# Attention and gating on one core: single VectorE events and quarter-step positions

**Profile.** One profiled execution on the slowest core, in us unless ns is written; L12 is line 12 of the kernel. 1 busy time (PEld: TensorE's weight loads), 2 busy tenths in 40 slices (PEclk: granted clock), 3 DMA queues, 4 the chain that ended last, 5 costly groups with the idle time before them and its releaser, 6 DMA issues.

```text
span 981.4 us, 50638 instructions
## 1 busy us (share of the span) xinstructions
PE 862.4 (88%) x21586; PEld 602.9 (61%) x21587; DVE 787.7 (80%) x2866; ACT 646.5 (66%) x1411; POOL 489.5 (50%) x812
## 2 busy tenths in 40 slices
PE   2788988899999989898999988898999989888892
PEld 1445655566667666666668666666667767565561
DVE  4379888998887789898877788997977788987674
ACT  2543767887767556797767656786776656778850
POOL 5211455665444546665544455664544445646751
PEclk9879999999999999999999999998999999999997
DMA  5221223242212333341212334341221333221031
GB/s 179 85 80 59 78 66 111 94 111 64 74 50 84 103 122 116 103 116 52 78 45 89 95 94 145 105 112 52 69 68 62 101 94 103 89 70 43 8 89 46
DMA packets 92518, 83.50 MB, mean 85 GB/s; under 512 B 17280, under 2 KB 91264, under 8 KB 92288
## 3 DMA queue, kind: packets, MB, share of 16 engines
q1 hardware_dynamic: 92288, 80.21, 25.8%
HBM read 20.65 MB, written 8.39 MB: 30 GB/s over the span
## 4 chain that ended last, share of the span: by engine, by line
PE 61%; DVE 20%; ACT 10%; issue 7%; POOL 1%; DMA 0%; SPq 0%; DVEq 0%; ACTq 0%; POOLq 0%
PE bank L936 11%; PE bank L893 11%; PE bank L789 10%; PE bank L918 9%; DVE bank L1346 7%; PE bank L803 5%; PE bank L773 5%; ACT probs L1046 4%; PE bank L955 3%; DVE attn L1398 2%; PE bank L706 2%; ACT pieces L1007 2%; ACT o_raw L1064 2%; DVE rest L1281 2%; DVE row_max L1346 2%
## 5 line engine op out<-in xcount | busy, mean ns | idle before, releaser
L1046 ACT ACTIVATE probs<-bank 128x384 f32<-128x384 f32 (+1 forms) x1024 | 466.0, 480 | 212.0 <-PE bank L918 205.0
L1346 DVE CUSTOM_DVE_ANT_0 bank<-bank,con 128x288 f32<-128x288 f32 x1024 | 497.4, 519 | 104.1 <-PE bank L893 95.2
L893 PE MATMUL bank<-k_stack,q_stack 96*32 96x288 bf16 x4096 | 322.0, 295 | 32.3 <-DVE row_max L1346 26.5
L918 PE MATMUL bank<-q_stack,k_stack 99*32 99x288 bf16 (+2 forms) x4096 | 316.0, 288 | 12.6 <-ACT probs L1046 10.0
L936 PE MATMUL bank<-probs,v_sb 128*32 128x128 f32 x5888 | 302.4, 276 | 2.0 <-ACT o_raw L1064 1.0
L1145 POOL TENSOR_SCALAR_AFFINE_SELECT probs<-probs 128x512 f32<-128x512 f32 x240 | 156.7, 653 | 228.8 <-ACT probs L1046 227.2
L936 PEld LDWEIGHTS bank<-probs,v_sb 128*32 128x32 f32 x5888 | 184.4, 112 | 40.8 <-issue 9.0
L893 PEld LDWEIGHTS bank<-k_stack,q_stack 96*32 96x32 bf16 x4096 | 119.5, 96 | 126.5 <-DVE row_max L1346 70.1
L1150 POOL TENSOR_SCALAR_AFFINE_SELECT probs<-probs 128x512 f32<-128x512 f32 x240 | 154.4, 643 | 30.2 <-ACT probs L1046 30.2
L789 PE MATMUL bank<-xnT,wqk_sb 128*32 128x256 f32 x2048 | 163.1, 395 | 0.7 <-ACT xnT L989 0.7
L918 PEld LDWEIGHTS bank<-q_stack,k_stack 99*32 99x32 bf16 x4096 | 118.9, 96 | 69.2 <-ACT probs L1046 46.5
(11 more groups left out here) (127 smaller groups left out, 744.8 us busy)
## 6 DMA issues: line engine op xcount, KB each, us to landing
q_stack<-pieces SPq DMA_DIRECT2D x384, 64.0 KB
k_stack<-pieces SPq DMA_DIRECT2D x384, 64.0 KB
x_ring<-in_x SPq DMA_DIRECT2D x28, 512.0 KB, 4.7
out_x<-x_ring SPq DMA_DIRECT2D x16, 512.0 KB, 3.5
attn<-in_x SPq DMA_DIRECT2D x4, 512.0 KB, 6.0
wback_sb<-in_wback SPq DMA_DIRECT2D x8, 256.0 KB, 6.0
q_stack<-neg_max SPq DMA_DIRECT2D x48, 16.0 KB, 2.2
probs<-in_wqk SPq DMA_DIRECT2D x1, 512.0 KB, 5.5
```

Source lines behind the costliest of these rows:

```text
L893: last = pe.matmul(a_ring[i % len(a_ring)][SP * s:SP * (s + 1), 0:WIN], q_stack[g % 2][0:KROWS, h, q:q + SP], k_stack[g % 2][0:KROWS, h, q ...
L918: last = pe.matmul(b_ring[i % len(b_ring)][SP * s:SP * (s + 1), start:final], k_stack[g % 2][0:SROWS, h, WINDOW + P * j + SP * s:WINDOW + ...
L1046: act.activation(probs[:, j % 4, h, c0:c1], b_ring[i % len(b_ring)][:, c0:c1], ACT.Exp, scale=LOGIT_SCALE).then_inc(S["exp_ready"], 1)
L1346: dve.tensor_tensor_reduce(out=a_ring[i % len(a_ring)][:, 0:WIN], in0=a_ring[i % len(a_ring)][:, 0:WIN], in1=mask, scale=1.0, scalar=con[: ...
```

**Old kernel.**

| what | value |
|---|---|
| median of 3 runs | 984.28 us (982.45 to 984.5) |
| the profiled execution's own time | 983.19 us |
| its span | 981.4 us |
| PE busy | 862.4 us, 88% |
| DVE busy | 787.7 us, 80% |
| ACT busy | 646.5 us, 66% |
| POOL busy | 489.5 us, 50% |
| chain that ended last | PE 61%, DVE 20%, ACT 10%, issue 7% |
| mean granted TensorE clock | 0.967 |

**Computes.**

```python
def reference(x, Wq, Wk, Wv, Wo, gate_w, w1, b1, w2, b2):   # x: (4, 2048, 256) float32
    x = x + 0.5 * _ffn(_layernorm(x), gate_w, w1, b1, w2, b2)
    x = x + _attn(_layernorm(x), Wq, Wk, Wv, Wo)
    x = x + 0.5 * _ffn(_layernorm(x), gate_w, w1, b1, w2, b2)
    return x

def _attn(x, Wq, Wk, Wv, Wo):             # 16 heads of 16, window 128, token 0 is global
    q = (x @ Wq.T).reshape(Bb, Tt, H, HD).transpose(0, 2, 1, 3)
    ...                                   # k and v alike
    attend = (dist <= WINDOW) | glb[:, None] | glb[None, :]
    logits = jnp.einsum('bhqd,bhkd->bhqk', q, k) * SCALE
    weights = softmax(jnp.where(attend, logits, -jnp.inf))
    out = jnp.einsum('bhqk,bhkd->bhqd', weights, v)
    return out.transpose(0, 2, 1, 3).reshape(Bb, Tt, Dd) @ Wo.T

def _ffn(tokens, ...):                    # 8 experts, top 2
    probs = softmax(x @ gate_w.T)
    top2_w, top2_idx = top_k(probs, 2)
    counts = jnp.bincount(a_e, length=E)
    keep = counts <= cap                  # an expert over its capacity gives nothing at all
    ...
```

**Modification.** All positions are now given in quarters, in tables relative to a batch or a group, instead of in steps with a few quarters. Three pieces of VectorE work become several events: the output tile's `OUT` becomes add, reciprocal and multiply in successive quarters; `MAX` becomes `MAX` (two operations), `P0` one quarter later and `PIECES` four quarters later; stage 0 of the first token's row uses one multiply with a broadcast in place of four. `FIRST` stages 0 and 1 and `GATE` are issued in four parts; the parts of `FIRST` stage 1 lie two quarters apart, those of stage 0 half a quarter, while those of `GATE` have the same position. Many other positions move by one to four quarters.

```diff
+        QK_AT = (-43, -27, -12, 5, 21, 38, 53, 69, 85, 101, 117, 133, 149, 165, 181, 197)
+        QK_APART = (2, 2, 2, 2, 2, 2, 1, 1, 1, 1, 1, 1, 1, 1, 2, 2)
+        STACK_LAG = 25
+        VALUES_AT = (36, 48, 56, 61, 72, 80, 88, 93)
+        VALUES_APART = (1, 1, 1, 2, 1, 1, 1, 0)
+        FIRST_AT = (-15, -1, 15, 35, 48, 61, 95, 111, 127)
+        FIRST_APART = (0.5, 2, 0.5, 0, 0, 0, 0, 1, 0)
+        EARLY_AT = (-79, -64, -48, -32)
+        EARLY = {'LOAD': -19, 'MOMENTS': (0, 2, 4, 6), 'RSTD': 6,
+                 'NORM': (12, 16, 16, 18), 'XT': 19, 'GATE': (29, 29, 29, 29)}
+        LATE_AT = (99, 115, 131, 147)
+        LATE = {'LOAD': -4, 'TURN_ATTN': 1, 'PROJECT': ((6, 7, 8, 9), (11, 12, 13, 14)), 'BASE': 2,
+                'GATE': (10, 10, 10, 10), 'MOMENTS': (14, 16, 19, 20), 'RSTD': 23, 'STORE': 19}
+        OUT_AT = (0, 0, -1, 0, -1, 0, 0, 0, 0, 0, 1, 0, 0, 0, -1, 0)
+        OUT = {'TURN': 0, 'ADD': 0, 'RECIP': 1, 'MULT': 2}
+        MAX_AT = {'KEY0': -1, 'TURN_MAX': 0, 'MAX': 1, 'PIECES': 5, 'P0': 2, 'EXP0': 7}
...
-                    begin(LAG_TURN + NT * n + 4 * q, 0, "TURN", 4 * n + q)
-                    end(LAG_TURN + NT * n + 4 * q, 1, "OUT", 4 * n + q)
+                    at = 4 * LAG_TURN + GROUP * n + 16 * q + OUT_AT[4 * g + q]
+                    begin(at + OUT["TURN"], "TURN", 4 * n + q)
+                    end(at + OUT["ADD"], "OUT_ADD", 4 * n + q)
+                    end(at + OUT["RECIP"], "OUT_RECIP", 4 * n + q)
+                    end(at + OUT["MULT"], "OUT_MULT", 4 * n + q)
...
-        FIRST_PARTS = (1, 1, 4, 1, 1, 1, 1, 4, 1)
+        FIRST_PARTS = (4, 4, 4, 1, 1, 1, 1, 4, 1)
...
-                                for g in range(NG):
-                                    last = dve.tensor_scalar(first_scaled[:, g, :], pick[:, g, :], m[:, g:g + 1],
-                                                             None, ALU.mult)
-                                last.then_inc(done, 1)
+                                dve.tensor_tensor(first_scaled[:, :, :], pick,
+                                                  m[:, 0:NG].unsqueeze(2).to_broadcast([P, NG, SP]), ALU.mult)\
+                                   .then_inc(done, 1)
...
-                            dve.reciprocal(recip[:, :, :], o_add[:, :, :, HD]).then_inc(free_sem("TURN", n), 1)
+                               .then_inc(free_sem("TURN", n), 1)
+                        elif kind == "OUT_RECIP":
+                            n, = n
                             dve.wait_ge(*emptied("TURN", n))
+                            dve.reciprocal(recip[:, :, :], o_add[:, :, :, HD]).then_inc(S["recip_ready"], 1)
```

More of the change, by code:

```diff
@@ L371, in stages @@
+        OUT = {'TURN': 0, 'ADD': 0, 'RECIP': 1, 'MULT': 2}
+        MAX_AT = {'KEY0': -1, 'TURN_MAX': 0, 'MAX': 1, 'PIECES': 5, 'P0': 2, 'EXP0': 7}
         def stages(nb, first):
             opens, begins, ends = {}, {}, {}
[L376 to L393, removed]
+            def opening(quarter, *event):
+                opens.setdefault(quarter, []).append(event)
+            def begin(quarter, *event):
+                begins.setdefault(quarter, []).append(event)
@@ L395, in stages, with end @@
+            def end(quarter, *event):
+                ends.setdefault(quarter, []).append(event)
+            BATCH, GROUP = 4 * NT * NG, 4 * NT
             order = []
@@ L397, in stages @@
                 for c in range(4):
[L398 to L402, removed]
+                    early = BATCH * b + EARLY_AT[c] if b else 8 * c - 64
+                    late = BATCH * (b + 1) + (LATE_AT if b < nb - 1 else LATE_AT_END)[c]
@@ new lines, in stages @@
+                    order.append((early + EARLY["MOMENTS"][0], "EARLY", b, c, early))
+                    order.append((late + LATE["MOMENTS"][0], "LATE", b, c, late))
+            order = [item[1:] for item in sorted(order, key=lambda item: item[0])]
+            for i, (phase, b, c, at) in enumerate(order):
+                plan = EARLY if phase == "EARLY" else LATE
+                end(at + plan["LOAD"] if b or phase == "LATE" else -96, "LOAD", i)
+                if phase == "LATE":
+                    for p in range(2):
+                        begin(at + LATE["TURN_ATTN"], "TURN_ATTN", i, p)
+                        opening(at + LATE["TURN_ATTN"] + 1, "TURN_ATTN_IN", i, p)
+                        for part, quarter in enumerate(LATE["PROJECT"][p]):
+                            begin(at + quarter, "PROJECT", i, p, part)
+                        opening(at + LATE["PROJECT"][p][3] + 1, "PROJECT_IN", i, p)
+                    end(at + LATE["BASE"], "BASE", i)
+                    end(at + LATE["STORE"], "STORE", i)
+                for t in range(4):
+                    end(at + plan["MOMENTS"][t], "MOMENTS", i, t)
+                end(at + plan["RSTD"], "RSTD", i)
@@ L403, in stages @@
                 if phase == "EARLY":
[L404 to L407, removed]
+                    for t in range(4):
+                        opening(at + EARLY["NORM"][t], "NORM", i, t)
                     for p in range(2):
[L409 to L422, removed]
+                        begin(at + EARLY["XT"], "XT", i, p)
+                        opening(at + EARLY["XT"] + 1, "XT_IN", i, p)
+                for part in range(4):
+                    begin(at + plan["GATE"][part], "GATE", i, part)
+                opening(at + plan["GATE"][3] + 1, "GATE_IN", i)
@@ L423, in stages @@
             for n in range(NG * nb):
+                b, g = divmod(n, NG)
                 for c in range(4):
-                    t = NT * (n - 1) + 5 + 4 * c
-                    apart = 1 if t < 0 or 10 <= t % (NT * NG) < 44 else 2
+                    at, apart = BATCH * b + QK_AT[4 * g + c], QK_APART[4 * g + c]
+                    if n == 0:
+                        at, apart = 4 * (5 + 4 * c - NT) + 1, 1
                     for part in range(4):
-                        begin(t, 1 + apart * part, "QK", n, c, part)
@@ L440, in stages @@
-                for q in range(4):
-                    begin(LAG_TURN + NT * n + 4 * q, 0, "TURN", 4 * n + q)
-                    end(LAG_TURN + NT * n + 4 * q, 1, "OUT", 4 * n + q)
+                        begin(at + apart * part, "QK", n, c, part)
+                    done = at + 3 * apart + 1
+                    opening(done, "PIECE1", n, c)
+                    end(done, "REST", n, c)
+                    opening(done + 2, "PIECE2", n, c)
+                    end(done + 2, "PIECE3", n, c)
@@ new lines, in stages @@
+                    end(GROUP * n + 16 * c - 44 + STACK_LAG + 1, "STACK", n, c)
+                at = GROUP * (n + 1)
+                end(at + MAX_AT["KEY0"], "KEY0", n)
+                begin(at + MAX_AT["TURN_MAX"], "TURN_MAX", n)
+                opening(at + MAX_AT["MAX"], "MAX", n)
+                opening(at + MAX_AT["PIECES"], "PIECES", n)
+                opening(at + MAX_AT["P0"], "P0", n)
+                opening(at + MAX_AT["EXP0"], "EXP0", n)
+                for q in range(4):
+                    at = 4 * LAG_TURN + GROUP * n + 16 * q + OUT_AT[4 * g + q]
[3 more added lines that the diff above has]
+                    end(at + OUT["MULT"], "OUT_MULT", 4 * n + q)
@@ L443, in stages @@
             for b in range(nb):
-                r = NT * NG * b
                 for u in range(NT // 2):
+                    at = BATCH * b + VALUES_AT[u]
                     for part in range(4):
[L447 to L454, removed]
@@ L455, in stages @@
-                end(r - 10 if b else -24, 0, "WBACK", b)
-                for stage, t in enumerate((-5, -1, 3, 7, 11, 15, 23, 27, 31) if b else (1, 3, 5, 7, 9, 11, 23, 27, 31)):
+                        begin(at + (VALUES_APART[u] * part if VALUES_APART[u] else part // 2), "VALUES", b, u, part)
+                    opening(at + (3 * VALUES_APART[u] or 1) + 1, "VALUES_IN", b, u)
+                end(BATCH * b - 40 if b else -96, "WBACK", b)
+                for stage, at in enumerate(FIRST_AT if b else FIRST_AT_OPENING):
+                    at += BATCH * b
@@ L457, in stages @@
                     for part in range(FIRST_PARTS[stage]):
-                        begin(r + t, 3 + part // 2, "FIRST", b, stage, part)
-                    late = (FIRST_PARTS[stage] + 1) // 2
-                    opening(r + t, 3 + late, "FIRST_OUT" if stage == 2 else "FIRST_IN", b, stage)
+                        begin(at + int(FIRST_APART[stage] * part), "FIRST", b, stage, part)
+                    at += int(FIRST_APART[stage] * (FIRST_PARTS[stage] - 1)) + 1
+                    opening(at, "FIRST_OUT" if stage == 2 else "FIRST_IN", b, stage)
@@ L461, in stages @@
                     if stage == 2:
-                        end(r + t, 3 + late, "FIRST_IN", b, stage)
+                        end(at, "FIRST_IN", b, stage)
             if first:
-                end(-18, 1, "ORDER_HEADS")
+                end(-71, "ORDER_HEADS")
                 for h in range(HG):
```

(114 more changed lines are left out.)

45 lines of the change are left out of this document (15 added, 30 removed).

**Forecast.** TensorE was taken to bound the kernel, busy 862 of 981 us. Gains of 13, 2, 2 and 2 us less some 9 of new waits left some 10 us: 974 us, between 963 and 986.

**Effect.** Faster: a run takes 2.6% less time than it did.

The changed kernel takes 959.02 us (954.2 to 961.33) against 983.67 us before; the ratio is 0.9744, with a 95% interval of 0.97 to 0.9788. That is 24.7 us faster, outside the forecast range on the fast side.

What follows compares the result with a forecast made beforehand.

Steps and rivals of the forecast that it cites:

- the first mechanism named: Stage A: its 26.5 us of stalls come from long VectorE work between two masks, the output tile's 1.3 us the longest regular one.
- three of the new positions: Gains of 2 us of 4.2 before the gates, 2 of 3.0 in first-row issue, 2 from smaller neighbours of the turn.
- less some 9 us of new waits: Output tile: the add, now in the quarter of its turn, waits longer and costs some 9 us.
- about half of 26.5 us comes back, 13: Stage A: splitting the output tile over three quarters gives back about half of TensorE's 26.5 us of stalls, 13 us.
- only 119 us of matmul idle time could be had: TensorE: busy 862 of 981 us with the same matmuls, so at most 119 us of idle time can be gained.
- one multiply in place of four lies off the path: First row: one multiply for four of 414 ns saves some 5 us of VectorE work, off TensorE's path.
- 2 us of gain had been hoped for: First row, stage 1: spreading its parts gives back 2 of its 3.0 us of issue time.
- where 2 were forecast: Gates: 2 of the 4.2 us that TensorE waits for VectorE before them come back.
- The fear of 992 us: Output tile: the add waits 0.3 us more 64 times, masks come late, the 13 us are eaten: 992 us; slower at 0.19.
- the turn of the maxima kept its 15.7 us of wait: Turn of the maxima: its 15.7 us stay for the most part, as it stands behind its group's last maximum, same quarter.

**Why the prediction was wrong in size.**

It forecast 974 us (963 to 986), 10 us faster; measured were 959.0 us, 24.7 us faster. The direction was right, and so was the first mechanism named: long VectorE work between two masks makes TensorE wait. The sum was not. It gave the output tile 4 us net (13 back from stage A's stalls, 9 lost to new waits), three of the new positions 6 us together, and the rest nothing.

- **The main cause** is the output tile: its VectorE work (add, reciprocal, multiply) is split over three quarters, and the add stands in the quarter of its turn. With this and the small changes of code alone, every other position as before, the kernel took 961.1 us against 983.6 (ratio 0.976, 0.970 to 0.981), 22.6 us less. Of that, 21.1 us lie in the three intervals between masks around each output tile. At one such tile the undivided work made stage A wait 0.51 us, while VectorE had idled 0.35 us just before; split and moved, the add takes the idle time and no mask waits behind more than one piece. At the new positions, with the maxima in one piece, the same two edits are worth 18.7 us (969.6 to 951.0). Each alone, at the old positions, gave less: the split begun one quarter late took 971.9 us (ratio 0.9895), the move in one piece 974.4 us (ratio 0.9934). The granted clock was higher with the output tile alone changed (0.975 to 0.979 against 0.955 to 0.969), and by estimate up to 11 of the 22.6 us may go together with it. In the profiled executions of the kernel before and of the changed one it was the same, 0.967.
- **The step "less some 9 us of new waits" had the wrong sign.** The add in the quarter of its turn does wait longer (28.7 us in the changed kernel against 10.8), but the masks' wait for stage A fell from 95.2 to 69.3 us: it waits where VectorE would largely have waited anyway. The earlier quarter alone, in the kernel before, made it 0.66% faster (0.35 to 0.97).
- **The step "about half of 26.5 us comes back, 13" used a row that does not measure the gain.** Those 26.5 us are the idle time between matmuls in which stage A waits for VectorE. The row fell by 9.5 us, to 17.0, while the kernel gained 24.7. With the add's move alone it even rose to 35.5 us, and the kernel was faster. The same row of the weight loads is no better: with the output tile alone changed it fell by 12.7 us (70.1 to 57.4), and in the fastest kernel, 951.0 us, it is 58.1 against 46.3 in the changed one. The sum of all waits of the weight loads follows the time within some 5 us: it fell from 253.4 us to 227.0 with the whole change, to 234.4 with the output tile alone, to 222.0 in the fastest kernel and to 247.2 with the move alone, where the spans fell by 22.6, 23.2, 32.7 and 11.4 us.
- **The premise that only 119 us of matmul idle time could be had** left out 7.4 us: of the 22.6 us by which the span fell, 15.2 are idle time and 7.4 are busy time of the same matmuls (862.4 to 855.0 us) at the same mean clock of 0.967. The Trainium skill, "Perfetto Trace Analysis", section "Identifying the Most-Contended Engine", says that the busy share of the matmuls is not a good measure of how close TensorE is to its roofline, because pipelined instructions look smaller in the trace, and to go by the busy share of the weight loads and the share of peak FLOP/s instead. This trace agrees as far as the matmuls' busy time is not fixed by the work; the busy share of the weight loads rose from 61% to 64%.
- **The other positions were put at 6 us at most.** The sum had three terms of 2 us for them, and nothing for the rest, without a reason. Alone, without any split and without the add's move, they gave 969.6 us against 983.6 (ratio 0.9861, 0.9824 to 0.9898), 14 us; on top of the output tile they gave 10.1 (961.1 to 951.0). Which of the positions do it was not tried one by one.
- **The split of the maxima costs time.** It was put at nothing. With the maxima put back in one piece, and the first key's exponential three quarters earlier again with them, the changed kernel took 951.0 us (ratio to before 0.9675, against 0.9744 with the split). The late pieces hold up the in-order queue of SyncE: in one group their copies start 4.24 us after the first mask instead of 1.76, and the next copies of queries and keys stand behind them. That this link carries the 8 us is not shown: at the old positions the split delays the copies as much and costs some 1 us (962.1 against 961.1). TensorE's issue idle differs too, 16.2 against 7.9 us.
- **Right:** one multiply in place of four lies off the path: with the changes of code alone the kernel took 981.1 us (ratio 0.9983, 0.9956 to 1.001). The first row's issue time fell from 3.0 to 2.3 us, where 2 us of gain had been hoped for, and the gates' waits fell by 0.8 us in all, where 2 were forecast. The fear of 992 us did not come true: no layout of the output tile that was run was slower than before.
- **Right in number, not in its reason:** the turn of the maxima kept its 15.7 us of wait, as was forecast because it stands in the same quarter as before. But with the output tile in one piece, the turn in that same quarter and all else as in the change, that wait is 6.1 us.

The parts add up when one takes them in an order. The output tile brings 983.6 to 961.1 us, the other positions bring that to 951.0, and the split of the maxima takes it back to 959.0: 22.6 plus 10.1 less 8.1 is 24.6 us, beside 24.7 measured. Each of these steps is uncertain by some 3 to 6 us, as the intervals of the ratios show. They are not the same in any order: the split of the output tile is worth 12.6 us in the new layout while the maxima are in one piece (963.6 to 951.0), and nothing that can be told once the maxima are split (959.3 to 959.0). Why it is worth nothing there is only known in part: without it stage A's weight loads wait 11.5 us longer for VectorE, and those of the turn of the maxima 9.3 us less.

**What to carry to other kernels.**

Do not price a change by one row of waits: add up all waits of the weight loads, and even then check it by a run. Put side work where its engine idles anyway, in pieces of one buffer's slack, even if it then waits longer in its own row. Test a part of a retimed schedule both alone and by taking it out of the whole, as the two can disagree. Look for what a later event holds up in an in-order queue of copies, and compare the granted clocks before a small difference is put down to a schedule.

**What was not expected of the hardware.**

PE's busy time isn't fixed by its matmuls: with the same matmuls it was 862.4 us before, 855.0 with the change and 848.6 with the maxima put back in one piece, at mean granted clocks of 0.967, 0.967 and 0.969. One copy takes about 0.6 us of SyncE's queue before the next can start, so the twelve copies of one chunk of queries and keys take at least some 7.6 us by this estimate (12 times 0.63, the distance of two starts), two steps of the pipeline. In the group looked at, the first of them started 9.0 us before the twelfth, as some took up to 1.9 us. The queue did not make up a delay at its head: with the maxima split, the first copy behind theirs came 3.0 us later after the group's first mask than with the maxima in one piece, the fourteenth 3.4 us and the twentieth 3.5 us.
